# Expert tiles whose hidden values are computed transposed, from weights that VectorE copies per tile

**Profile.** How to read it: one execution, slowest core, us unless ns; L and a number is a source line. 1 busy time by engine, 2 the same in 40 slices (tenths; PEclk the granted TensorE clock), 3 DMA queues, 4 the chain that set the end, 5 groups by cost and what they waited for, 6 DMA issues and landing times. The chain is left out here.

```text
span 1670.0 us, 28425 instructions
## 1 busy us (share of the span) xinstructions
PE 1347.4 (81%) x8143; PEld 1040.3 (62%) x8146; DVE 1109.9 (66%) x2438; ACT 868.8 (52%) x2065; POOL 852.8 (51%) x974
## 2 busy tenths in 40 slices
PE   5999999574883699999999999775887784637994
PEld 4888988463662599999999999521222233224663
DVE  5777775645336467677676676669999995864444
ACT  4777776441231366666666666565545554721221
POOL 4555554323764366566566566414666663024552
PEclk9999999586996699999999999876989998557998
DMA  3222221421112100000000000100000002020113
GB/s 81 66 67 63 66 66 42 82 78 42 45 43 64 48 22 23 19 18 21 18 18 21 18 21 5 47 0 1 0 1 0 0 0 101 1 76 24 38 38 91
DMA packets 91846, 61.60 MB, mean 37 GB/s; under 512 B 13299, under 2 KB 85881, under 8 KB 91762
## 3 DMA queue, kind: packets, MB, share of 16 engines
q1 hardware_dynamic: 86194, 51.12, 11.2%
q0 software_dynamic: 4992, 9.32, 2.1%
q10 hardware_dynamic: 576, 0.13, 0.0%
HBM read 43.71 MB, written 17.73 MB: 37 GB/s over the span
## 5 line engine op out<-in xcount | busy, mean ns | idle before, releaser
L633 POOL TENSOR_TENSOR x_probs<-x_probs,x_recip_den 128x578 f32<-128x578 f32 (+1 forms) x192 | 213.7, 1113 | 228.1 <-DVE x_recip_den L541 228.1
L1888 POOL TENSOR_TENSOR ss_states_c<-ss_states,ss_c_rows 128x1024 f32<-128x1024 f32 x64 | 151.3, 2365 | 85.8 <-DVE ss_states L1856 76.5
L1806 PE MATMUL ss_y_ps<-ss_states_c,all_ident 128*128 128x512 f32 x256 | 135.2, 653 | 44.8 <-POOL ss_states_c L1888 35.8
L310 PE MATMUL x_probs_T_ps<-all_ident,x_probs 128*96 128x128 f32 (+2 forms) x1152 | 159.1, 274 | 11.0 <-DVE x_probs_T_lo L560 4.2
L424 ACT ACTIVATE x_probs_T_hi<-x_probs_T_ps 97x768 fp32r<-97x768 f32 x128 | 103.9, 811 | 102.6 <-PE x_probs_T_ps L310 102.6
L560 DVE TENSOR_TENSOR x_probs_T_lo<-x_probs_T_ps,x_probs_T_hi 97x768 fp32r<-97x768 f32 x128 | 122.5, 957 | 49.8 <-ACT x_probs_T_hi L424 47.2
L310 PEld LDWEIGHTS x_probs_T_ps<-all_ident,x_probs 128*96 128x96 f32 (+2 forms) x1152 | 134.0, 136 | 26.3 <-issue 11.8
L1856 DVE TENSOR_TENSOR_SCAN ss_states<-ss_decay,ss_drive 128x1024 f32<-128x1024 f32 x64 | 146.0, 2282 | 0.0
L415 ACT ACTIVATE x_probs<-x_scores,x_neg_max 128x289 f32<-128x289 f32 x256 | 125.8, 500 | 4.5 <-DVE x_neg_max L534 3.0
L323 PE MATMUL x_values_ps<-x_probs_T_hi,x_ctx_rows_hi 96*128 96x256 f32 (+1 forms) x384 | 119.1, 310 | 1.2 <-DVE x_probs_T_lo L560 0.8
L275 PE MATMUL x_keys_T_ps<-all_QT,all_M 128*128 (+1 forms) x768 | 109.4, 288 | 13.0 <-PEq L735 6.6
(11 more groups left out here) (434 smaller groups left out, 3600.2 us busy)
## 6 DMA issues: line engine op xcount, KB each, us to landing
x_ctx_rows<-in_ctx SPq DMA_DIRECT2D x64, 96.0 KB
kv_a<-x_normed_rows SPq DMA_DIRECT2D x64, 96.0 KB
x_ctx_rows<-kv_a SPq DMA_DIRECT2D x64, 96.0 KB
moe1w_w_in_T<-in_moe_w_in_T SPq DMA_DIRECT2D x8, 512.0 KB, 6.9
x_ctx_rows<-in_ctx SPq DMA_DIRECT2D x64, 32.5 KB
kv_b<-x_normed_rows SPq DMA_DIRECT2D x64, 32.5 KB
x_ctx_rows<-kv_b SPq DMA_DIRECT2D x64, 32.5 KB
moe0w_w_in_T<-in_moe_w_in_T SPq DMA_DIRECT2D x8, 256.0 KB, 4.1
```

What stands on the lines that cost most here:

```text
L310: last = pe.transpose(Tp[0:rows[c], o // 512, o % 512:o % 512 + P], Pr[:, par(j), r, cols[c]:cols[c] + rows[c]], w["ident"][:])
L633: pool.tensor_tensor(Pr[:, par(j)], Pr[:, par(j)], RD[:, par(j), :].rearrange("p (r o) -> p r o", o=1).to_broadcast([P, 2, KEYS]), ALU.mul ...
L1806: last = pe.matmul(Yp[:, h, :], w["ident"][:], HC[:, i % 2, h, :], start=(n == 0), stop=(n == NS - 1))
L1888: pool.tensor_tensor(HC[:, i % 2], H[:, i % 2], both(cs[:, i % 2, :]), ALU.mult).then_inc(s_hc, 1)
```

**Timings so far.**

| | before |
|---|---|
| median of three runs | 1676.88 us |
| the profiled execution's own time | 1671.8 us |
| its span in the profile | 1670.0 us |
| layer 0, first to last hidden product's start | 399.5 to 508.4 us |
| layer 1, first to last hidden product's start | 1515.5 to 1644.4 us |
| busy in 440 to 460 us (layer 0): TensorE, VectorE, ScalarE, GpSimd | 17.94, 6.88, 6.15, 13.90 us |
| busy in 1600 to 1620 us (layer 1): TensorE, VectorE, ScalarE, GpSimd | 19.74, 8.97, 5.25, 11.94 us |
| granted TensorE clock in both of these windows | 1.00 |

**Computes.**

```python
# layer 0
for eid in range(e):
    w = jnp.sum(jnp.where(idx == eid, vals, jnp.zeros((), x.dtype)), axis=-1)
    h = jax.nn.gelu(x_flat @ w1[eid].T, approximate=False)
    y = h @ w2[eid].T
    out = out + w[:, None] * y
...
# layer 1
g = jnp.einsum('td,efd->etf', xt, Wg)
u = jnp.einsum('td,efd->etf', xt, Wu)
h = jax.nn.relu(g) * u
out_e = jnp.einsum('etf,edf->etd', h, Wd)
out = jnp.einsum('te,etd->td', combine, out_e)
```

**Change tried.** The hidden products swap their operands: 128 columns of the weights are now the stationary operand and the transposed rows the moving one, so that the hidden values come out transposed, in four pieces per product. To have the stationary operand at a fixed address, VectorE copies the expert's input weights into one of two buffers for each tile (512 columns in layer 0, 1,024 in layer 1), through a register that it loads itself. The transposes of the hidden values on TensorE and their eviction on VectorE are gone. The output products of tile j follow the hidden products of tile j+1 directly, and they have two PSUM banks instead of one. On VectorE the copy of tile j+2 stands in front of the gate product of tile j+1, and the eviction of tile j's output behind it.

```diff
--- before.py
+++ after.py
@@ -1077,14 +1077,12 @@
         Xg = sb("rows_gathered", [P, NGB, D])
         XT = sb("rows_T", [D, 2, P])
         Hd = sb("hidden", [P, 2, FF])
+        W1t = sb("w_in_of_tile", [P, 2, NW, FF])
         Rl = sb("relu", [P, 2, FF]) if gated else None
-        HT = sb("hidden_T", [P, 2, FC, P])
         Yr = sb("rows_out", [P, NYB, D])
         Yl = [w["O"], w["N"] if gated else sb("rows_back", [P, NT, D])]
         Hb = [[ps(f"hidden_ps{n}{i}", [P, FF]) for i in range(2)] for n in range(NW)]
-        NHT = 1 if gated else 2
-        Tb = [ps(f"hidden_T_ps{i}", [P, FC, P]) for i in range(NHT)]
-        Yb = ps("out_ps", [P, D])
+        Yb = [ps(f"out_ps{i}", [P, D]) for i in range(2)]
         Xb = ps("rows_T_ps", [P, P])
         Rbank = ps("router_ps", [P, NQ])
         Rb = Rbank[:, 0:NT * E].rearrange("p (t e) -> p t e", e=E)
@@ -1107,9 +1105,9 @@
             return 16 * (layer * len(range(j % NYB, NS_T, NYB)) + j // NYB + 1)
 
         s_back = [sem(f"rows_back{q}") for q in range(Q)]
-        s_xp, s_xt, s_h, s_act, s_tp, s_ht, s_yp, s_yr, s_x, s_relu = (
-            sem(n) for n in ("rows_T_ps", "rows_T", "hidden_ps", "hidden", "hidden_T_ps", "hidden_T", "out_ps",
-                             "out_rows", "x_added", "relu"))
+        s_xp, s_xt, s_h, s_act, s_yp, s_yr, s_x, s_relu, s_w1 = (
+            sem(n) for n in ("rows_T_ps", "rows_T", "hidden_ps", "hidden", "out_ps", "out_rows", "x_added", "relu",
+                             "w_in_of_tile"))
 
         def sync(sp):
             for q in range(Q):
@@ -1203,25 +1201,20 @@
             def hidden(j):
                 expert[j] = pe.value_load(ej[0:1, j:j + 1], min_val=0, max_val=E - 1)
                 pe.wait_ge(s_xt, j + 1)
+                pe.wait_ge(s_w1, j + 1)
                 wait(pe, s_act, j - 1)
                 for n in range(NW):
-                    last = pe.matmul(Hb[n][j % 2][:], XT[:, j % 2, :],
-                                     W1[:, bass.ds(expert[j], 1), n, :].rearrange("p e f -> p (e f)"), start=True,
-                                     stop=True)
+                    for c in range(FC):
+                        f = slice(c * P, (c + 1) * P)
+                        last = pe.matmul(Hb[n][j % 2][:, f],
+                                         W1t[:, j % 2, n, f], XT[:, j % 2, :], start=True, stop=True)
                 last.then_inc(s_h, 1)
 
-            def hidden_T(j):
+            def output(j):
                 pe.wait_ge(s_act, j + 1)
-                wait(pe, s_ht, j - NHT + 1)
+                wait(pe, s_yr, j - 1)
                 for c in range(FC):
-                    last = pe.transpose(Tb[j % NHT][:, c, :], Hd[:, j % 2, c * P:(c + 1) * P], w["ident"][:])
-                last.then_inc(s_tp, 1)
-
-            def output(j):
-                pe.wait_ge(s_ht, j + 1)
-                wait(pe, s_yr, j)
-                for c in range(FC):
-                    last = pe.matmul(Yb[:], HT[:, j % 2, c, :],
+                    last = pe.matmul(Yb[j % 2][:], Hd[:, j % 2, c * P:(c + 1) * P],
                                      W2[:, bass.ds(expert[j], 1), c, :].rearrange("p e d -> p (e d)"),
                                      start=(c == 0), stop=(c == FC - 1))
                 last.then_inc(s_yp, 1)
@@ -1232,15 +1225,12 @@
             pe.wait_ge(s_w2, 16 * E)
             pe.wait_ge(s_ej, 2)
             hidden(0)
-            for j in range(NS_T + 1):
+            for j in range(NS_T):
                 if j + 2 < NS_T:
                     rows_T(j + 2)
                 if j + 1 < NS_T:
                     hidden(j + 1)
-                if j < NS_T:
-                    hidden_T(j)
-                if j >= 1:
-                    output(j - 1)
+                output(j)
 
         def scalar(act):
             act.wait_ge(s_dve, 2)
@@ -1257,7 +1247,7 @@
                     wait(act, s_act, j - 1)
                     act.activation(Rl[:, j % 2, :], Hb[0][j % 2][:], ACT.Relu).then_inc(s_relu, 1)
                 else:
-                    wait(act, s_tp, j - 1)
+                    wait(act, s_yp, j - 1)
                     act.activation(Hd[:, j % 2, :], Hb[0][j % 2][:], ACT.Gelu).then_inc(s_act, 1)
 
             rows_T(0)
@@ -1347,29 +1337,33 @@
 
             def gate(j):
                 dve.wait_ge(s_relu, j + 1)
-                wait(dve, s_tp, j - 1)
+                wait(dve, s_yp, j - 1)
                 dve.tensor_tensor(Hd[:, j % 2, :], Hb[1][j % 2][:], Rl[:, j % 2, :], ALU.mult).then_inc(s_act, 1)
-
-            def hidden_T(j):
-                dve.wait_ge(s_tp, j + 1)
-                wait(dve, s_yp, j - 1)
-                dve.tensor_copy(HT[:, j % 2], Tb[j % NHT][:]).then_inc(s_ht, 1)
 
             def rows_out_ready(j):
                 dve.wait_ge(s_yp, j + 1)
                 if j >= NYB:
                     dve.wait_ge(s_sc[j % NYB], scattered(j - NYB))
-                dve.tensor_copy(Yr[:, j % NYB, :], Yb[:]).then_inc(s_yr, 1)
-
+                dve.tensor_copy(Yr[:, j % NYB, :], Yb[j % 2][:]).then_inc(s_yr, 1)
+
+            def weights(j):
+                e = dve.value_load(ej[0:1, j:j + 1], min_val=0, max_val=E - 1)
+                wait(dve, s_h, j - 1)
+                dve.tensor_copy(W1t[:, j % 2].rearrange("p n f -> p (n f)"),
+                                W1[:, bass.ds(e, 1)].rearrange("p e n f -> p (e n f)")).then_inc(s_w1, 1)
+
+            dve.wait_ge(s_w, 16 * E)
+            dve.wait_ge(s_ej, 2)
+            weights(0)
+            weights(1)
             if gated:
                 gate(0)
-            for j in range(NS_T + 1):
+            for j in range(NS_T):
+                if j + 2 < NS_T:
+                    weights(j + 2)
                 if gated and j + 1 < NS_T:
                     gate(j + 1)
-                if j < NS_T:
-                    hidden_T(j)
-                if j >= 1:
-                    rows_out_ready(j - 1)
+                rows_out_ready(j)
             if out is not None:
                 for q in range(Q):
                     add(dve, q)
```

**After the run.** Faster: a run takes 2.4% less time than it did.

The changed kernel took 1636.14 us (median of four runs, 1634.29 to 1638.67) against 1678.66 us for the kernel before (median of four, 1670.65 to 1684.37): a ratio of 0.9764, 95% interval 0.9734 to 0.9794. The prediction said 1657 us, and 1643 to 1674 as the range. The profiled execution took 1638.67 us (span 1636.9 us), 33.1 us less than the span of the profile before.

The account below looks back on a forecast made before the run. TensorE was taken to bound layer 1, and GpSimd's 2.6 us a tile to stop layer 0. Layer 1's -16 us and layer 0's -6 us gave -22 us, less a little for new waits: 1657 us, range 1643 to 1674.

Parts of the forecast that it names:

- The transposes in layer 1: Layer 1 expert stage: transposes leave TensorE's path, 0.44 us a tile; about 2.95 us a tile, -0.4 x 39 = -16 us.
- with its present small gaps: Layer 1: TensorE's unbroken matmul run keeps its existing gaps, at about 2.95 us a tile.
- The 3.32 us: Layer 1 before the change: time from one tile to the next, with TensorE as the bound.
- the -6 us: Layer 0: TensorE would fall to 2.0 us, but GpSimd's 2.6 stops the tile; about -0.15 x 39 us.
- The weight copy: VectorE: 0.69 us in layer 0, at most 1.38 in layer 1; two tiles ahead and under half busy, expected to hide.
- the case against: Layer 1: TensorE waits for VectorE's 1.38 us copy; 4.2 us a tile, near 1703 us; slower by over 1%: 0.10.
- new waits: Whole kernel: a little taken off the -22 us gain for waits that the change might add.
- its sum of 22: Both expert stages: layer 1's -16 us and layer 0's -6 us together, -22 us.

**Why the forecast had the direction but half the size.**

The kernel went from 1675 to 1636 us, where 1657 was forecast with 1643 as the lower end. The gain has two causes: the transposes that are gone (20 us are lost when they alone are put back), and a loop of gathers that the change opened (22 us are gained when it alone is opened in the kernel before). The forecast had the first of them.

**The transposes in layer 1: right, but only with the loop open.** The forecast took 0.44 us a tile off a full TensorE, in all 16 us. With four transposes per tile put back into the changed kernel, whose results nobody reads, the chain of waits showed 0.44 us more per tile, layer 1 took 16.4 us more and the kernel 1656.19 us, 20 us more than the changed one. Without the other cause they would not have been worth that: with no transposes but the output products left one tile late, layer 1 took 120.2 us from first to last eviction of outputs, 4.4 us less than before, and a buffer wait that this experiment added is in it. That the forecast's 16 us came out is in this sense luck: another step of the change, which it didn't count, had to open the way.

**The loop of gathers: missed, about 20 us.** The other cause is that the output products stand one tile earlier. GpSimd issues the gather of tile j+6 behind the scatter of tile j; with outputs a tile late this loop through eviction, scatter, gather, landing and register load had only two tile periods for a latency that varied from 6.3 to 7.4 us in layer 1, where two tiles of TensorE's own work are 6.4, and the kernel before lost what was over. Three measurements say so. The kernel before with eight gather buffers in place of six, and nothing else, took 1653.58 us, 22 us less. The changed kernel with all its transposes put back, but its outputs at their new place, was still 19 us faster than before, 4 us of it in the first output of each stage. And the changed kernel with its output products put back one tile later took 1664.12 us, 28 us more, some of it from a buffer wait that this experiment added.

**The step that failed** was what the forecast held fixed: it had no term for the output products' new place, and took layer 1 as TensorE's unbroken run "with its present small gaps" at 2.95 us a tile, and layer 0 as a TensorE stage with GpSimd right behind it. The gaps were no constant. They were the loop showing through, 0.2 us a tile in layer 1 (3.36 us on average, where TensorE's own work was 3.16), and with the loop opened they vanished: 2.79 us a tile, TensorE busy 90.00 of 90 us. The 3.32 us that the forecast read off one tile held 0.16 us of such a gap: its first hidden products show 1.88 us, the next ones 1.72. In layer 0 the loop set the pace, at 2.90 us a tile, above GpSimd's 2.6 and above TensorE's 2.3 (an estimate: half of 1.72, and 0.44, 0.89 and 0.11 us, from layer 1's rows).

**Layer 0: right floor, wrong size and wrong reason.** The forecast let it stop at GpSimd's two DMA instructions, 2.6 us, and so it did: scatter and gather follow each other with 0.30 us of issue between them, and a tile took 2.67 us. But the -6 us were -10.5, and most of them didn't come from the transposes: these cost 1.0 us there when they were put back, and with eight gather buffers the kernel before took 92.9 us from first to last eviction of layer 0 with them, less than the changed kernel's 96.6.

**The start of each stage was left out of the sum.** From the first hidden products to the first output it is 1.7 us less in layer 0 and 2.8 us less in layer 1, 4.5 us in all. Most of this is again the output products' place, which puts the hidden products of one tile less in front of the first output: with the transposes put back, 1.2 and 2.6 us of it stayed.

**VectorE: right.** The weight copy was to be at most 1.38 us for 1,024 columns and 0.69 us for 512, and to hide. It took 0.69 us and 0.43 us, and no copy held layer 1 up: TensorE waited for nothing there. So the case against, a copy that stands between relu and gate product and makes 4.2 us a tile, did not come about. Nor was anything due for "new waits", for which the forecast had taken 2 us off its sum of 22.

A theory that fell on the way: that the second output bank let TensorE's register load run ahead. With the wait of a single bank put back the kernel took 1638.22 us and layer 1 kept 2.79 us a tile. What stays open is the swap of operands by itself, since no run had it without the rest; by the rows its hidden products take 1.79 us in sixteen records, where four took 1.72. Open too are the 4 us by which the medians differ more than the two stages.

**What to carry to other kernels.**

Before a term is priced on the engine that looks full, count the turns of every closed loop through buffers: if a load is issued only behind the store of an earlier tile, the loop's latency divided by the turns between them is a floor for the tile, and it is the number of buffers that sets the turns. Small gaps on a busy engine that a profile puts down to "issue" are worth following to the landing that the queue was waiting for; here one buffer count, 6 to 8, was worth 22 us in the old kernel. A gap can also hide inside the row of a group of matmuls, so such rows are worth comparing from tile to tile. A reordering that comes along with a removal is a change of its own, and is priced by itself.

**What the runs showed of the hardware.**

A chain of waits that reads as one unbroken engine can still be paced by another: before, TensorE was busy 96.8 of 100 us in layer 1, its waits named ScalarE for 2.6 us and the gathers' DMA for 0.2, and yet eight gather buffers in place of six took 7.3 us off the time from that layer's first eviction of outputs to its last.

VectorE copied 1,024 float32 columns within SBUF in 694 ns (median) and 512 in 427 ns; the difference is 0.52 ns a column. From PSUM it copied 512 columns in 681 ns (mean) and 128 in 280, which is 1.04 ns a column. The Trainium skill, "VectorE: DVE Perf Modes", section "Mode 2×_2P — use both read ports for one tensor", says that a float32 copy with source and destination in SBUF handles two elements a cycle; the trace agrees, as far as half the price of a column out of PSUM can say it.

GpSimd's DMA instructions got longer while such a copy ran. In layer 1 of the changed kernel the gather instruction, which the copy falls on, took 1151 ns (median) where it had taken 973 before, and the scatter kept 1019; with the transposes put back the copy fell on the scatter, which took 1242 ns, while the gather was back at 977. The Trainium skill, "GPSIMD Engine Reference", section "1. Specifications", says that GpSimd shares its SBUF interfaces with VectorE, with contention in a two-port mode; the trace agrees, with 0.18 to 0.22 us an instruction. These longer instructions cost nothing that can be seen here, but 1.15 us, 1.02 us and twice 0.30 us of issue add up to 2.77 us a tile, against TensorE's 2.79: GpSimd now has no room left in layer 1 either.
